# Side work of a scan dealt out anew over its steps, and a 64-row score matmul run on 128 rows

**Profiler page.** The page is one execution under the profiler, slowest core; times in us unless marked ns, Lnnn a source line. Parts: engine busy times, 40 slices in busy tenths (PEclk is TensorE's granted clock), DMA queues, the critical chain, the costliest instruction groups (busy, mean ns, idle before and its releaser), DMA issues.

```text
span 776.9 us, 17558 instructions; the slowest of 8 cores (774.3 to 776.9 us)
## 1 busy us (share of the span) xinstructions
PE 615.3 (79%) x3947; PEld 475.3 (61%) x3947; DVE 679.0 (87%) x5471; ACT 508.8 (65%) x2167; POOL 296.7 (38%) x588
## 2 busy tenths in 40 slices
PE   4455555788966588886658888589999999999995
PEld 2333433566644356664435666468888888888884
DVE  1999999999999999999999999789778788778765
ACT  2787777677776767777676777446566575565642
POOL 2344352356644235664423567332312303215001
PEclk9999999999999999999999999999999999999997
DMA  4122126000000000000000000000000000000000
GB/s 99 44 68 63 48 68 191 2 2 2 0 2 2 2 2 0 2 2 2 2 0 2 2 2 2 0 1 1 1 1 1 1 2 1 1 1 1 2 1 14
DMA packets 5814, 12.48 MB, mean 16 GB/s; under 512 B 976, under 2 KB 2640, under 8 KB 5584
## 3 DMA queue, kind: packets, MB, share of 16 engines
q1 hardware_dynamic: 5712, 11.37, 5.1%
HBM read 11.10 MB, written 0.26 MB: 15 GB/s over the span
## 4 chain that ended last, share of the span: by engine, by line
PE 48%; DVE 42%; ACT 5%; issue 3%; POOL 1%; DMA 1%; POOLq 0%; DVEq 0%; ACTq 0%
PE bank L1257 8%; PE bank L1543 7%; DVE terms L974 7%; PE bank L1367 6%; PE bank L1570 6%; DVE rz_row L948 5%; DVE k_scores L966 5%; DVE terms L956 4%; DVE coeffs L979 4%; DVE terms L934 4%; PE bank L1348 4%; DVE terms L961 3%; PE bank L1585 3%; PE bank L1584 3%; DVE bank L956 3%
## 5 line engine op out<-in xcount | busy, mean ns | idle before, releaser
L1348 PE MATMUL bank<-base_scores,raw 32*32 32x31 f32 (+15 forms) x896 | 131.7, 231 | 133.2 <-DVE raw L961 117.1
L1348 PEld LDWEIGHTS bank<-base_scores,raw 32*32 32x32 f32 x896 | 79.2, 135 | 207.1 <-DVE raw L961 179.1
L685 ACT ACTIVATE bank<-k_scores,shift 32x32 f32<-32x32 f32 x448 | 139.0, 310 | 77.0 <-DVE k_scores L966 62.3
L692 ACT ACTIVATE k_scores<-bank,rz_row 32x31 f32<-32x31 f32 (+1 forms) x448 | 117.0, 261 | 18.7 <-PE bank L1348 16.9
L974 DVE CUSTOM_DVE_ANT_0 terms<-k_scores,bank,rz_row 32x32 f32<-32x32 f32 x446 | 111.5, 250 | 5.4 <-ACT k_scores L692 5.4
L961 DVE CUSTOM_DVE_ANT_0 terms<-coeffs,bank 32x32 f32<-32x32 f32 x448 | 95.0, 212 | 0.0
L966 DVE SCALAR_TENSOR_TENSOR k_scores<-bank,rz_row,shift 32x1 f32<-32x1 f32 x447 | 92.0, 206 | 0.0
L823 ACT COPY pT<-bank 128x512 f32<-128x512 f32 x64 | 37.5, 586 | 80.1 <-PE bank L1257 78.7
L979 DVE TENSOR_SCALAR coeffs<-raw,rz_row 32x1 f32<-32x1 f32 x448 | 88.3, 197 | 0.1
L934 DVE CUSTOM_DVE_ANT_0 terms<-k_scores,bank 32x32 f32<-32x32 f32 x447 | 84.6, 189 | 0.0
L956 DVE CUSTOM_DVE_ANT_0 terms<-k_scores,bank 32x32 f32<-32x32 f32 x447 | 80.1, 179 | 0.0
(11 more groups left out here) (249 smaller groups left out, 1749.1 us busy)
## 6 DMA issues: line engine op xcount, KB each, us to landing
wraw<-in_wsplit SPq DMA_DIRECT2D x21, 256.0 KB, 2.7
wo<-in_wo SPq DMA_DIRECT2D x1, 4096.0 KB, 16.3
rows<-in_rows SPq DMA_DIRECT2D x1, 320.0 KB, 5.0
xs<-in_x SPq DMA_DIRECT2D x1, 256.0 KB, 2.8
w<-in_w SPq DMA_DIRECT2D x1, 256.0 KB, 5.3
out<-res SPq DMA_DIRECT2D x2, 128.0 KB, 1.9
attn_rows<-in_attn_rows SPq DMA_DIRECT2D x1, 128.0 KB, 4.2
wsel<-in_wsel SPq DMA_DIRECT2D x1, 128.0 KB, 4.2
```

What stands on the lines that cost most here:

```text
L685: nc.scalar.activation(by_slot(e_row[n % 2]), row(m, u), ACT.Exp, bias=shift[:, n % 2:n % 2 + 1], scale=-1.0, accum_out=z_row[n % 2]).then ...
L692: nc.scalar.activation(key_block(m)[:, u, after(u):], column_bank[:, 0:ROWS - after(u)], ACT.Identity, scale=rz_row[:, n % 4:n % 4 + 1]).t ...
L1348: nc.tensor.matmul(column_bank[:, 0:ROWS - after(u)], raw[:, n % 4:n % 4 + 1].to_broadcast([KEYS, KEYS]), base_scores[:, m % 2, after(u):R ...
```

**Starting point.**

| | before |
|---|---|
| median of 3 runs | 778.89 us (778.21 to 779.56) |
| the profiled execution | 778.68 us |
| its span, slowest core (core 3) | 776.9 us |
| PE busy | 615.3 us (79%) |
| DVE (VectorE) busy | 679.0 us (87%) |
| ACT (ScalarE) busy | 508.8 us (65%) |
| POOL (GpSimd) busy | 296.7 us (38%) |
| chain that ended last | PE 48%, DVE 42%, ACT 5% |

**Computes.**

```python
def step(buf, q_i):                    # buf: the last 64 rows; 448 steps, one after the other
    ki = concatenate([buf, zeros((B, 1, D))], axis=1)
    scores = einsum('bwd,d->bw', q_i[:, None, :] * ki, w2_w) + w2_b[0]
    alpha = softmax(scores, axis=1)
    v_i = einsum('bwd,bw->bd', ki, alpha)
    return concatenate([buf[:, 1:, :], v_i[:, None, :]], axis=1), v_i
...
q, k = rope(x @ Wq), rope(x @ Wk)      # H = 16 heads of P = 64
gv = gate(x, Wsel_v)                   # the best 2 of 8 experts
v = einsum('bsd,bhse,hedp->bhsp', x, gv, Wv)
att = softmax(einsum('bhsp,bhtp->bhst', q, k) / sqrt(P), axis=-1)
o = einsum('bhst,bhtp->bhsp', att, v)
return einsum('bhsp,bhse,hepd->bsd', o, gate(x, Wsel_o), Wo)
```

**Patch.** ScalarE's and TensorE's side work stands at other steps of a tile, and some of it uses other banks. The logarithm of the old part is split from its exponential, the first row of a tile's own scores from the rest. The sums of the next tile's base scores that don't need the last step start ahead of the tile's last column. The counts that tell of tokens' base and values are now two semaphores. VectorE's wait for the next tile's own scores stands later in its step. In the attention, the high part of the keys lies in a tile of 128 rows with one half of the rows zero for each head, cleared once by GpSimd, and the first score matmul takes all 128 rows.

```diff
-HALVES_AT = (2, 4, 8, 9, 10, 12, 14, 15)
-HALF_VALUES = ((2, 3, 4, 2), (5, 6, 8, 7), (7, 3, 9, 2), (8, 2, 10, 6), (11, 2, 14, 1), (13, 3, 15, 3), (14, 5, 2, 7))
+HALVES_AT = (2, 5, 6, 7, 9, 10, 12, 15)
+HALF_VALUES = ((2, 3, 5, 2), (4, 6, 6, 7), (5, 5, 7, 3), (7, 3, 9, 3), (11, 2, 12, 7), (13, 3, 15, 2), (14, 5, 2, 4))
-VT_BANK_HALF, SCORES_BANK_HALF, MEANS_BANK_HALF = 1, 4, 6
+VT_BANK_HALF, SCORES_BANK_HALF, MEANS_BANK_HALF, BAND_BANK_HALF = 1, 4, 2, 6
-V_TRANSPOSE, V_EXP, V_LOG, V_SIGMOID, X1_STATS, X1_MOMENTS = (0, 2), (0, 4), (0, 8), (0, 9), (0, 12), (0, 13)
-X2_STATS, X2_MOMENTS, X2_TRANSPOSE, XT_COPY = (1, 4), (1, 5), (1, 11), (1, 14)
-LOGITS, GATE_EXP, GATE_LOG, GATE_SIGMOID = (2, 2), (2, 4), (2, 8), (2, 9)
+V_TRANSPOSE, V_EXP, V_LOG, V_SIGMOID, X1_STATS, X1_MOMENTS = (0, 2), (0, 5), (0, 7), (0, 9), (0, 12), (0, 13)
+X2_STATS, X2_MOMENTS, X2_TRANSPOSE, XT_COPY = (1, 4), (1, 5), (1, 11), (1, 12)
+LOGITS, GATE_EXP, GATE_LOG, GATE_SIGMOID = (2, 2), (2, 5), (2, 7), (2, 9)
...
+        kh = sb("kh", [P, 2, S], F32R)
-        kh = sb("kh", [P, S], F32R)
-        res = sb("res", [P, ST, D])
+        res = probs[:, 0, :].rearrange("p (t d) -> p t d", t=ST)
...                                                            (GpSimd)
             mean_products(FIRST)
+            nc.gpsimd.memset(kh[:].bitcast(F32), 0.0).then_inc(s["kh_cleared"], 1)
...                                                            (ScalarE, scan)
-                between = {5: lambda: base_by_token(m), 6: lambda: values_by_token(m - 1)}
+                between = {}
                 if m + 1 < TILES:
-                    between |= {3: lambda: old_softmax(m + 1), 7: lambda: old_weights(m + 1), 11: lambda: old_means(m + 1),
-                                13: lambda: own_scores(m + 1)}
+                    between |= {3: lambda: old_softmax(m + 1), 4: lambda: old_log(m + 1), 8: lambda: old_weights(m + 1),
+                                11: lambda: old_means(m + 1), 13: lambda: own_old_scores(m + 1), 14: lambda: own_scores(m + 1)}
...
-                    if u == 7 and m > FIRST:
-                        base_further(m)
                     if u in between:
                         between[u]()
+                    if u == 8:
+                        values_by_token(m - 1)
+                    if u == 11:
+                        base_by_token(m)
+                    if u == (11 if m < TILES_OF_TOKENS else 10) and m > FIRST:
+                        base_further(m)
...                                                            (ScalarE, attention)
-                nc.scalar.copy(kh[qa, :], sk[ka, head, :].bitcast(F32)).then_inc(s["kh_ready"], 1)
+                if m < 2:
+                    act.wait_ge(s["kh_cleared"], 1)
+                nc.scalar.copy(kh[qa, head, :], sk[ka, head, :].bitcast(F32)).then_inc(s["kh_ready"], 1)
...                                                            (VectorE, one step)
-                if u == TILE - 2 and m + 1 < TILES:
-                    dve.wait_ge(s["band_ready"], 2 * (m + 1 - FIRST) + 2)
...
                     own.written(second)
+                    if u == TILE - 2:
+                        dve.wait_ge(s["band_ready"], 2 * (m + 1 - FIRST) + 2)
                     own.count(shift_of(n + 2, column_of(n + 1)))
...                                                            (TensorE, scan)
-                between = {4: lambda: base_by_token(m)}
+                between = {3: lambda: base_by_token(m)}
...
+                    if u == TILE - 1 and m + 1 < TILES:
+                        next_means(m)
                     column(k * TILE + u)
                     if u == TILE - 1:
                         if m + 1 < TILES:
-                            next_means(m)
                             next_values(m)
                         half_taken(m, VT_BANK_HALF)
                         values_by_feature(m)
                     if u == OLD_MEANS_AT:
-                        half_taken(m - 1, MEANS_BANK_HALF)
+                        half_taken(m, MEANS_BANK_HALF)
...
-                    if u == TILE - 2:
-                        pe.wait_ge(s["tok_ready"], 2 * k + 2)
-                        if k:
-                            pe.wait_ge(s["v_moved"], k + 1)
-                    if u == 4 and m > FIRST:
+                    if u == 3 and m > FIRST:
                         base_further(m)
...                                                            (TensorE, attention)
-                        a = halves[head]
-                        nc.tensor.matmul(bank[t % 2][:], sq[a, head, q], kh[a, :], start=True, stop=False)
+                        nc.tensor.matmul(bank[t % 2][:], sq[:, head, q], kh[:, head, :], start=True, stop=False)
                         nc.tensor.matmul(bank[t % 2][:], sq[:, head, q], sk[:, head, :],
                                          start=False, stop=True).then_inc(s["s_mm"], 1)
```

More of the change, by code:

```diff
@@ L257, in build @@
             f_ready f_transposed fT_ready q_mm q_ready signs_ready q_padded prev_mm prev_ready v0_mm v0_ready
-            max_ready e_ready c_ready c_kept col_mm col_ready vT_mm v_moved base_mm base_ready further_mm further_ready tok_mm tok_ready v_stored
+            max_ready e_ready c_ready c_kept col_mm col_ready vT_mm v_moved base_mm base_ready further_mm further_ready tok_mm tok_ready v_tok_ready v_stored
             c_reset far_filled scores old_max old_exp ln_z_ready old_norm eT_mm eT_ready mean_mm mean_ready means_kept
@@ L261, in build @@
             x2_ready x2_transposed xtn_ready logits e_gate e_held xhi_ready xlo_ready
-            v_mm qk_mm qk_read vm_ready v_ready qk_ready qk_transposed qk_high kh_ready qk_low
+            v_mm qk_mm qk_read vm_ready v_ready qk_ready qk_transposed qk_high kh_cleared kh_ready qk_low
             s_mm s_max s_exp p_transposed pT_ready o_mm u_ready u_transposed uT_sb uT_low wo_split sum_inverted y_mm yT_ready z_transposed
@@ L628, in old_softmax, with old_log @@
                                      accum_out=z_old[:]).then_inc(s["old_exp"], 1)
+            def old_log(m):
+                k = m - FIRST
                 act.wait_ge(s["old_exp"], k + 1)
@@ L662, in values_by_token, with own_old_scores @@
             def values_by_token(m):
-                nc.scalar.copy(v_tok[:, m % FIRST, :], bank[7][0:TILE, 2 * P:3 * P]).then_inc(s["tok_ready"], 1)
-            def own_scores(m):
+                nc.scalar.copy(v_tok[:, m % FIRST, :], bank[7][0:TILE, 2 * P:3 * P]).then_inc(s["v_tok_ready"], 1)
+            def own_old_scores(m):
                 k = m - FIRST
@@ L670, in own_scores @@
                 nc.scalar.copy(band(m, 0, 1), bank[5][0:KEYS, 0:TILE].unsqueeze(1)).then_inc(s["band_ready"], 1)
+            def own_scores(m):
                 nc.scalar.activation(band(m, 1, NEXT + 1),
@@ L750, in _ @@
             old_softmax(FIRST)
+            old_log(FIRST)
             old_weights(FIRST)
             old_means(FIRST)
+            own_old_scores(FIRST)
             own_scores(FIRST)
@@ L1287, in old_means @@
                     if k:
-                        pe.wait_ge(s["tok_ready"], 2 * k)
                         pe.wait_ge(s["mean_ready"], k)
+                if i == FIRST - 2 and k:
+                    pe.wait_ge(s["v_tok_ready"], k)
                 last = nc.tensor.matmul(bank[5][:, P:P + TILE], v_tok[:, (m - FIRST + i) % FIRST, :],
@@ L1314, in next_means @@
                 pe.wait_ge(s["means_kept"], m + 1 - FIRST + 1)
-                pe.wait_ge(s["tok_ready"], 2 * (m - FIRST) + 2)
+                pe.wait_ge(s["tok_ready"], m - FIRST + 1)
+                pe.wait_ge(s["v_tok_ready"], m - FIRST + 1)
                 if m > FIRST:
@@ L1354, in values_by_feature @@
                 pe.wait_ge(s["c_kept"], (k + 1) * TILE)
+                pe.wait_ge(s["tok_ready"], k + 1)
                 nc.tensor.matmul(bank[6][:, 0:TILE], base_tok[:, m % 2, :], coeffs[:, m % 2, slot(m)],
@@ L1403, in ahead @@
                         if i == MEANS_BANK_HALF:
+                            pe.wait_ge(s["band_ready"], 2 * (m - FIRST) + 2)
+                        if i == VT_BANK_HALF:
+                            pe.wait_ge(s["v_moved"], m - FIRST + 1)
+                        if i == BAND_BANK_HALF:
                             pe.wait_ge(s["band_ready"], 2 * (m + 1 - FIRST) + 2)
@@ L1644, in _ @@
             pe.wait_ge(s["w_split"], NW)
+            pe.wait_ge(s["kh_cleared"], 1)
             queries_keys(0, 0, 0)
```

**After the run.** Change in run time: -3.6%.

The changed kernel takes 750.97 us (median of 4 runs, 750.65 to 751.19) against 779.22 us for the one before in the same job: 28.25 us less, ratio 0.9638 (95% interval 0.9622 to 0.9655). The profiled execution took 750.65 us.

A forecast was written before the change was run, and what follows sets the result against it. The prediction took VectorE to bound the scan and TensorE the attention; 778.9 us less 5 for the scan and 16 for the attention gave 758 us, range 750 to 767.

The forecast's parts named there:

- TensorE sets the pace of the attention: In attention, TensorE is busy 140.00 of 140 us, VectorE about 111, so each of 64 units pays for its score pair.
- The weight load behind the 64-row matmul is late because of the 64 rows: In attention's score pair, the 128-row matmul's load comes late, 0.43 us after the 64-row start; 128 rows bring usual pitch.
- The gain of the attention, 16 us: Two gaps per score pair give back 0.28 us, 64 times, 18 us; counted as 16 us.
- The 2 us that were set aside for VectorE's chained pieces: In attention, 18 us was counted as 16, as VectorE's pieces are nearly 0.7 us long and chained through ScalarE.
- The scan gives back 5 us: In the scan, dealing out the side work anew returns 5 us of at most 9.9 us.
- The 9.9 us of listed waits: VectorE's scan waits, 5.4 us before the second-row product and 4.5 before the reciprocal, are the most the scan can return.
- Some waits will only move to other steps: In the scan, some of VectorE's 9.9 us idle time moves to other steps, so only 5 us is counted.
- The strongest way to the other side: Attention gains nothing; ScalarE's copies ahead of exponentials in 28 tiles cost about +10 us: 789 us; chance of slower 0.03.
- The clearing of the key tile on GpSimd: At the scan's start, the added clearing on GpSimd has little weight; GpSimd's other work starts behind it.

**Why the prediction was right in direction, and where a term was off.**

The main cause of the 28.25 us is the first score matmul of the attention on 128 rows instead of 64. With that part alone the kernel took 756.14 us against 778.91 us, 22.8 us less; with the scan part alone 772.80 us, 6.1 us less. The forecast was 758 us (750 to 767); 750.97 us was measured, near the low end.

**TensorE sets the pace of the attention: held.** It was busy for 140.00 of 140 us before and for 139.27 of 140 after, at a granted clock of 1.00 in both, it did 1118 matmuls in a window of 140 us where it had done 1014, and in both kernels the chain that ended last runs over TensorE alone from 540 to 680 us.

**The weight load behind the 64-row matmul is late because of the 64 rows: held, and can be put more exactly.** With the 64-row matmul issued twice the kernel took 794.16 us (one run), 15.3 us more than before, which is 64 x 0.24 us: by the chain that ended last the second one takes the usual 0.23 us of a 512-column matmul, with its load under the first, while the first and the 128-row one behind take 0.42 and 0.43 us. The cost lies at the changes between row counts, not in the 64-row matmul. The Trainium skill, "TensorEngine Tiling (Array Packing)", section "Key Properties", states that changing the tiling mode, not merely the tile, drains TensorE. The trace agrees in what it costs: 0.38 us are lost where the matmuls go to 64 rows and back, and no more when two of 64 rows stand there instead of one.

**The gain of the attention, 16 us: too small by 7.** This is the term that was mis-sized. It counted the gap ahead of the 64-row matmul and the one inside the pair (0.085 + 0.195 = 0.28 us a unit, 18 us) and took the third, the 0.33 us between the 128-row score matmul and the transposes, as one that may stay. It went too: the three gaps are 0.24, 0.22 and 0.24 us now, 0.38 us a unit, 64 x 0.38 = 24 us. In the trace before, the 128-row matmul of the pair started together with its own late load, at 578.25 us, and the transposes' load started only 0.12 us after that; in the changed kernel the transposes' load starts with the second score matmul. So the delay reached one matmul further than it was counted for. The 2 us that were set aside for VectorE's chained pieces came out in size, as 22.8 of 24 us arrived, but not by their reason. Most pairs follow each other 0.39 us sooner (3.29 us became 2.90, 4.00 became 3.61), about one in eight only 0.2 us sooner, and the chain shows no VectorE in this stretch. Why that one in eight gained less is open.

**The scan gives back 5 us: right in size, by luck in part, as the largest place was not named.** The scan part alone measured 6.1 us, and the scan of the trace is 5.6 us shorter. The prediction named one place, the tile's first step, where ScalarE's base-score copy stands ahead of the exponential and the sums now start before the last column. The wait there was real (3.3 us in 13 times) and went, but with the column now behind the sums another of 2.2 us took its place; with those sums put behind the last column again the kernel took 751.55 us, not to be told from 750.97. The largest piece was another: at step 8 of a tile TensorE had a matmul of the old means and a half of the expert values in the same step, and this kept the next column back and stretched step 10 by 0.47 to 0.59 us in 14 of 28 tiles. With a half moved back to step 8 the kernel took 756.78 us, 5.8 us more.

**The 9.9 us of listed waits are the most that the scan can give: missed.** The two listed waits fell by only 1.6 us (9.9 to 8.3), while the scan became 5.6 us shorter. With one more copy of ScalarE moved, from step 12 of a tile to step 13, they fell by 7.5 us (to 2.4), and the scan by 9.5 (473.5 to 464.0). The list of waits holds less than they cost. Short waits are not in it: at step 5 ScalarE's copy of the tokens' base stood ahead of the exponential, and the next reciprocal came 0.13 us late in most tiles. That is 3.3 us in all, of which 0.5 us are listed as waits. In the kernel before:

```profile
195.40 0.25 ACT L660 COPY base_tok<-bank 32x128 f32<-32x128 f32 x1 [0.40 <-PE bank L1338]
...
195.56 0.31 ACT L685 ACTIVATE bank<-k_scores,shift 32x32 f32<-32x32 f32 x1
...
195.77 0.07 DVE L934 DVE_READ_ACCUMULATOR2_ANT shift<- 32x1 f32 x1
...
195.95 0.16 DVE L948 RECIPROCAL rz_row<-bank 32x1 f32<-32x1 f32 x1
```

VectorE is idle here from 195.84 to 195.95 us, and no wait stands beside it. The change moved this copy to step 11, and what step 5 has over 1.00 us fell from 3.3 to 0.1 us; no run moved this copy alone.

**Some waits will only move to other steps: held, and over half went that way.** Steps 0, 3, 5 and 10 lost 12 us together, steps 7, 9 and 12 gained 6.6. The largest new one is a copy of ScalarE at step 12 that waits 0.57 us for a half made at step 11, with an exponential queued behind it. With this copy at step 13 the kernel took 746.46 us, 4.5 us less than the changed kernel.

**The strongest way to the other side did not come.** It had attention gaining nothing and ScalarE's copies costing 10 us. Its second half was real in kind: a copy at step 12 stood ahead of an exponential and cost 4.5 us, which the rest of the scan's gain outweighed.

The clearing of the key tile on GpSimd cost nothing that shows: with the attention part alone, which contains it, the steps of the scan had 26.4 us in sum over 1.00 us each, against 26.5 before.

**What to carry to other kernels.**

When one matmul of 64 rows stands between matmuls of 128, look at three starts, not one: its own, that of the next, and that of the one after. If the weight load of the next starts together with its matmul and not under the one before, padding the operand with zero rows can pay; here it gave up to 0.38 us each time on an engine that set the pace. In a loop of fixed steps, list each engine's side work step by step: here two pieces of TensorE in one step, or a copy whose source was made only a step earlier, cost 0.4 to 0.5 us each time. The total of the waits doesn't say at which step, and it is no upper bound of what can be gained: take the start times of the loop's one fixed instruction and add up what each step has over the plain pitch.

**What the runs showed of the hardware that was not expected.**

A change in row count costs in two gaps. With one 64-row matmul among 128-row ones the delays are 0.085 us ahead of it, 0.2 us ahead of the 128-row one and 0.1 us ahead of the 128-row matmul after that, though those last two have the same row count. With two 64-row matmuls in a row the four gaps are 0.33, 0.34, 0.32 and 0.34 us, each about 0.1 us over the pitch. Both fit one estimate from these rows: each change adds some 0.09 us ahead of the first matmul with the new row count and 0.10 us ahead of the one after it, 0.19 us in all, 0.38 us for going to 64 rows and back.

A short wait costs more than its row says. Before the change the wait of the second-row product for the column copy was 5.4 us in 15 times. 14 of them, 5.0 us, stood at step 10, and these 14 steps were 7.0 us over the plain pitch in sum. Part of the difference is overlap. In a step that waits for nothing the product starts 0.14 us after the instruction ahead of it, which takes 0.21 us (195.19 and 195.33 us of the span), while a wait is counted only from that instruction's end (it starts at 183.36, the product at 183.95, and 0.38 us are listed of the 0.45 lost).

The Trainium skill, "TensorE: Matmul & The Clock Gate", section "Step-by-step: what each phase is for", says that the time of a weight load goes by its columns and not by its row count. The trace agrees: the 64-row load takes 0.18 to 0.19 us and the 128-row load 0.19 us. The padding to 128 rows therefore added nothing to the load. It added nothing to the matmul either: a further 64-row matmul of 512 columns cost 0.24 us, and 128-row ones of 512 columns follow each other every 0.22 to 0.24 us.
